# A quantile stage rebuilt around signed counts: half-position clips to -1..1, two count buffers, one difference buffer

## The chip, the core and the metric

The kernel runs on one core of a Trainium2 chip. The metric is device time in microseconds (us), from one execution of the whole program. TensorE does the matmuls (PE; PEld is its weight load), VectorE is DVE, ScalarE is ACT, GpSimd is POOL, and SyncE (SP) issues the DMAs. Each engine works through its own instructions in order, and they meet at semaphores.

## What is computed

Four graph layers run one after the other on 64 graphs of 128 nodes and 64 channels, with a normalization after each. The change is in the third layer, which for every node and channel takes a weighted sum of the 0.25, 0.5 and 0.75 quantiles of the neighbours' values:

```python
vals = jnp.where(valid[..., None], x[:, None, :, :], big)
sv = jnp.sort(vals, axis=2)                  # ragged: m valid neighbours
for tau, wt in zip([0.25, 0.5, 0.75], [0.25, 0.5, 0.25]):
    pos = jnp.clip(tau * (m - 1.0), 0.0)
    lo, hi = floor(pos), ceil(pos)
    agg = agg + wt * (gather(lo) * (1 - frac) + gather(hi) * frac)
```

The kernel gathers nothing. It sorts each channel over all 128 nodes once, with gaps between neighbouring sorted values. For a node i and a sorted value q, the number of neighbours of i at or above (or below) q tells by how much the gap at q enters the quantile: that number, less the wanted position, clipped to an interval of length one, times the gap, summed over q. Counts, clips and sums are the work of this stage.

## The kernel before

`sort_columns` (L818 to L939) sorts 32 pairs of graphs in 16 turns on DVE with max8 and match_replace. ACT copies two graphs side by side into `stage` (L850), PE transposes them into `colp` (L878), and DVE copies them to `rest` and sorts. Then come the gaps, and three bf16 parts of the sorted values (`Sparts`) and of the gaps (`gaps`).

`quantiles` (L950 to L1211) works through 64 graphs in a loop over pairs of graphs. Per graph there are 16 sets of 4 channels and 32 tiles of 2 channels.
- SP copies the graph's sorted values into single rows of `rows`, with 12 DMAs (L997).
- POOL copies the graph's values and gaps to fixed places (L1017 to L1021), DVE does the same for the neighbour matrix `negV` (L1060, L1062). So the matmuls of this stage have fixed addresses.
- PE broadcasts a set's sorted values into `srow` (L1144), DVE compares them with the node values (L1079), PE multiplies the result with the neighbour matrix into `cnt` (L1161, L1165: three quantiles at once, type A tiles; L1167: a bare count, type N), ACT copies `cnt` to `copies` (L1044, L1046), DVE adds the positions for type N (L1092) and clips to 0..1 (L1103), and PE reduces the clips against the gaps into `aggp`, six matmuls of 3 columns a tile (L1178). DVE adds up the three parts once per graph (`keep`, L1084).

The order on each engine is written out by hand. PE does broadcast, count, reduce; the reduction runs `CLIP_LAG` = 6 tiles behind.

A block ends when all its engines are done, and the next block begins then. `home` holds the node values in its first third and the transposed adjacency `adjT` in the rest; only the fourth layer (`gru`, L1399) still reads `adjT` after the second. There PE takes an operand at an address that follows the loop counter.

Of the kernel before, what the change touches and what calls it, by code (L numbers as in the profile page):

```python
# [19 lines left out]
P = 128  # L20
# [798 lines left out]
def sort_columns(nc, t):  # L819
# [3 lines left out]
    with ExitStack() as ctx:  # L823
# [3 lines left out]
        stage = sb("stage", [P, 2, 2 * C], F32)  # L827
        rest = sb("rest", [P, 2, P], F32)
        top = sb("top", [P, 2, P], F32)
# [8 lines left out]
        staged, turned, work, gstaged, gturned, gkept, split = (  # L838
            sem(n) for n in ("staged", "turned", "work", "gstaged", "gturned", "gkept", "split"))
        PER = 2 + 16 * 2 + 15 * 2 + 31 + 2  # L840
        block = ctx.enter_context(nc.Block())

        @block.scalar
        def _(act):
            def body(i, first):
                for p in range(2):
                    if not first:
                        act.wait_ge(turned, 2 * i + p - 1)
                    pair = bass.ds(4 * i + 2 * p, 2)
                    act.copy(stage[:, p].rearrange("k (g c) -> k g c", g=2), t.xs[:, pair]).then_inc(staged, 1)  # L850
            body(0, True)
            with act.Fori(1, TURNS) as i:
                body(i, False)
            act.wait_ge(split, 7)

            def turn(j, p):
                act.wait_ge(gturned, j + 1)
                act.mul(gapT[:, bass.ds(4 * j, 4)], gapp[:, p], 0.25).then_inc(gkept, 1)
            rounds(act, PAIRS // 4, turn)

        @block.gpsimd
        def _(gp):
            gp.wait_ge(split, 2)
# [8 lines left out]
        def _(pe):  # L872
            def body(i, first):
                for p in range(2):
                    pe.wait_ge(staged, 2 * i + p + 1)
                    if not first:
                        pe.wait_ge(work, i * PER - PER + 3)
                    pe.transpose(colp[:, p, 0:P], stage[:, p], t.eye[:]).then_inc(turned, 1)  # L878
            body(0, True)
            with pe.Fori(1, TURNS) as i:  # L880
                body(i, False)
# [60 lines left out]
SETS = C // 4  # L942
TILES = C // 2

TYPE = ["AANAANAANAANAANA"[n % 16] for n in range(TILES)]
CLIP_LAG = 6
ABOVE, COPIES, CLIPS = 4, 4, 8


def quantiles(nc, t):  # L950

    with ExitStack() as ctx:
# [3 lines left out]
        SPAN = C // 4  # L956
        rows = sb("rows", [P, 2, SPAN * P], BF16)
        left = sb("left", [P, 3, P], BF16)
        base = sb("base", [P, 2, 3, P], BF16)
        pos1 = sb("pos1", [P, 2, 3, P], F16)  # L960
        nv = sb("nv", [P, 2, P], BF16)
        xg = sb("xg", [P, 2, C], F32)
        gap1, gap2 = sb("gap1", [P, 2, C, 3], BF16), sb("gap2", [P, 2, C, 3], BF16)
        nil = sb("nil", [P, C, 3], BF16)
        above = sb("above", [P, ABOVE, 4, P], BF16)
        copies = sb("copies", [P, COPIES, 2, 3, P], BF16)
        shifted = sb("shifted", [P, 2, 2, 3, P], BF16)
        clips = sb("clips", [P, CLIPS, 2, 3, P], BF16)
# [3 lines left out]
        set_, set_gp, prep, prep_gp, summed, based, bcast, compared, counted, taken, moved, clipped, reduced, kept = (  # L972
            sem(n) for n in ("set", "set_gp", "prep", "prep_gp", "summed", "based", "bcast", "compared", "counted", "taken",
                             "moved", "clipped", "reduced", "kept"))
        rows_in = [sem(f"rows_in{p}") for p in range(2)]
        MOVES = TYPE.count("N")
        move = [TYPE[:n].count("N") for n in range(TILES)]
# [8 lines left out]
        starts = lambda g: isinstance(g, int) and g == 0  # L986
        ends = lambda i, p: isinstance(i, int) and i == PAIRS - 1 and p == 1

        @block.sync
        def _(sp):  # L990
            def flatten(i, p):
                g = 2 * i + p
                at_least(sp, bcast, (g - 1) * SETS)
                for s in range(3):
                    for q in range(4):
                        at = 64 * p + SPAN * q
                        sp.dma_start(rows[32 * q + s:32 * q + s + 1, p, :].rearrange("o (c k) -> o c k", c=SPAN),  # L997
                                     t.Sparts[at:at + SPAN, s, bass.ds(i, 1), :].rearrange("c o k -> c (o k)")).then_inc(rows_in[p], 16)
            sp.wait_ge(set_, 4)
            flatten(0, 0)  # L1000

            def body(i):
                for p in range(2):
                    if not ends(i, p):
                        flatten(i + p, 1 - p)
            pair_loop(sp, body)

        @block.gpsimd
        def _(gp):
            gp.memset(nil[:], 0.0).then_inc(set_gp, 1)  # L1010
            gp.wait_ge(set_gp, 1)

            def prepare(i, p):
                g = 2 * i + p
                at_least(gp, compared, (g - 1) * SETS)
                at_least(gp, reduced, (g - 1) * TILES)
                gp.tensor_tensor(out=xg[:, p], in0=t.xs[:, bass.ds(g, 1), :].rearrange("p o c -> p (o c)"), in1=nil[:, :, 0],  # L1017
                                 op=ALU.add).then_inc(prep_gp, 1)
# [540 lines left out]
```

## Time and profile before

| what | us |
|---|---|
| median of 3 runs (4181.82 to 4185.9) | 4182.07 |
| the profiled execution | 4184.64 |
| its span, first to last instruction | 4182.9 |
| PE busy / DVE busy / ACT busy in the span | 3257.2 / 3418.6 / 2402.0 |

The profile is of one execution. Its span leaves 1.74 us of the profiled execution's time outside. Busy shares are averages over stages with different limits, so the stages are read one by one. PEclk is the TensorE clock that was granted, 1.00 for 2.4 GHz and 0.50 for 1.2 GHz.

### The profile page before, as it was taken

What the parts mean: (1) busy time and instruction counts of PE and PEld (TensorE: products, weight loads), DVE (VectorE), ACT (ScalarE), POOL (GpSimd) and SP (SyncE); (2) the same over time, 40 slices, a digit from 0 to 9 for tenths busy, and PEclk for the clock granted to TensorE, in tenths of its full rate; (3) what the DMA queues carried; (4) which work ended last, traced back from release to release, by engine and by line L of the source; (5) the groups of instructions that cost most, each with busy time, mean ns of one, the idle gap of its engine ahead of it and who ended that gap; (6) DMA issues with size and microseconds to landing.
All of it is one profiled execution on the core that took longest, in us unless ns stands there. A gap on an engine that the chain in (4) does not pass through costs nothing. (4 is left out here: it accounts for less than half of the span.)

```text
span 4182.9 us, 112578 instructions
## 1 busy us (share of the span) xinstructions
PE 3257.2 (78%) x37664; PEld 2089.5 (50%) x37664; DVE 3418.6 (82%) x7634; ACT 2402.0 (57%) x3490; POOL 415.9 (10%) x562
## 2 busy tenths in 40 slices
PE   5659999999998742000799999999999999998464
PEld 3326666666665532000466666666666666665232
DVE  9649999999996268898899999998998998996434
ACT  5758888888885100000577777777777777775111
POOL 4001111111112121001000000000000000001000
PEclk8879999999997555555899999999999999999676
DMA  4774444444443000000000000000000000000000
GB/s 123 202 194 101 94 98 102 96 94 102 99 93 104 0 1 0 0 0 0 3 3 2 1 2 2 2 2 2 2 2 2 2 2 2 2 2 3 5 0 20
DMA packets 345784, 163.40 MB, mean 39 GB/s; under 512 B 293217, under 2 KB 335010, under 8 KB 345250
## 3 DMA queue, kind: packets, MB, share of 16 engines
q1 hardware_dynamic: 345730, 162.70, 15.6%
q8 instruction: 31, 0.51, 0.1%
q14 instruction: 23, 0.19, 0.0%
HBM read 64.97 MB, written 39.85 MB: 25 GB/s over the span
## 5 line engine op out<-in xcount | busy, mean ns | idle before, releaser
L1044 ACT CAST q_copies<-q_cnt 128x768 bf16<-128x768 f32 x1408 | 1107.8, 799 | 550.6 <-PE q_cnt L1165 489.0
L490 DVE TENSOR_SCALAR cmps<-bank 128x1024 bf16<-128x1024 f32 x768 | 940.8, 1225 | 82.0 <-PE bank L534 42.5
L534 PE MATMUL bank<-home,still 128*128 128x512 bf16 x3072 | 914.8, 379 | 23.7 <-DMA home<-u_rows 22.5
L472 ACT ACTIVATE cmps<-bank 128x1024 bf16<-128x1024 f32 x768 | 787.8, 1026 | 199.3 <-PE bank L534 198.9
L1161 PE MATMUL q_cnt<-q_base,ones 128*128 128x384 bf16 x2816 | 691.6, 327 | 100.4 <-ACT q_copies L1044 68.5
L1079 DVE TENSOR_TENSOR q_above<-q_srow,q_xg 128x512 bf16<-128x512 f32 x1024 | 699.7, 683 | 10.9 <-PE q_srow L1144 8.3
L510 PEld LDWEIGHTS red<-one_v,cmps 128*128 128x128 bf16 x12288 | 526.9, 96 | 351.9 <-issue 0.8
L1165 PE MATMUL q_cnt<-q_nv,q_above 128*128 128x384 bf16 x2816 | 687.1, 326 | 0.0
L1178 PEld LDWEIGHTS q_aggp<-q_gap,q_clips 128*128 128x128 bf16 x12288 | 580.4, 96 | 182.5 <-DVE q_clips L1103 0.6
L1178 PE MATMUL q_aggp<-q_gap,q_clips 128*128 128x3 bf16 x12288 | 593.1, 165 | 0.5 <-DVE q_clips L1103 0.5
L1103 DVE TENSOR_SCALAR q_clips<-q_copies 128x768 bf16<-128x768 bf16 x1408 | 509.6, 366 | 33.9 <-PE q_aggp L1178 20.1
L510 PE MATMUL red<-one_v,cmps 128*128 128x4 bf16 x12288 | 526.2, 165 | 0.6 <-DVE cmps L490 0.3
L1092 DVE TENSOR_TENSOR q_shifted<-q_copies,q_pos 128x768 bf16<-128x768 bf16 x640 | 362.7, 567 | 147.0 <-ACT q_copies L1046 139.4
L1144 PE MATMUL q_srow<-q_rows,pick 128*128 128x512 bf16 x1024 | 392.5, 384 | 45.8 <-DVE q_above L1079 35.6
L1165 PEld LDWEIGHTS q_cnt<-q_nv,q_above 128*128 128x128 bf16 x2816 | 272.9, 97 | 185.1 <-issue 0.5
L1161 PEld LDWEIGHTS q_cnt<-q_base,ones 128*128 128x128 bf16 x2816 | 193.6, 96 | 246.0 <-ACT q_copies L1044 195.2
L1046 ACT CAST q_copies<-q_cnt 128x256 bf16<-128x256 f32 x640 | 241.4, 377 | 14.4 <-PE q_cnt L1167 14.1
L878 PE MATMUL s_colp<-eye,s_stage 128*128 128x128 f32 x32 | 11.0, 446 | 293.9 <-DVE s_rest L910 267.1
L1103 DVE TENSOR_SCALAR q_clips<-q_shifted 128x768 bf16<-128x768 bf16 x640 | 224.8, 351 | 0.0
L534 PEld LDWEIGHTS bank<-home,still 128*128 128x128 bf16 x3072 | 182.4, 96 | 29.3 <-issue 24.1
L1017 POOL TENSOR_TENSOR q_xg<-home,q_nil 128x64 f32<-128x64 bf16 (+1 forms) x64 | 19.7, 308 | 1681.8 <-PE q_aggp L1178 1681.7
L1167 PE MATMUL q_cnt<-q_nv,q_above 128*128 128x128 bf16 x1280 | 175.1, 218 | 0.1
(254 smaller groups left out, 3087.8 us busy)
## 6 DMA issues: line engine op xcount, KB each, us to landing
still<-away SPq DMA_DIRECT2D x128, 384.0 KB
still<-v_rows SPq DMA_DIRECT2D x128, 144.0 KB
weights<-wstage SPq DMA_DIRECT2D x16, 768.0 KB, 6.1
one_v<-weights SPq DMA_DIRECT2D x64, 192.0 KB, 2.8
q_rows<-Sparts SPq DMA_DIRECT2D x768, 4.0 KB, 1.7
u_rows<-ustage SPq DMA_DIRECT2D x16, 576.0 KB, 5.1
v_rows<-vstage SPq DMA_DIRECT2D x16, 576.0 KB, 7.3
home<-u_rows SPq DMA_DIRECT2D x256, 36.0 KB
```

The lines of the kernel that those rows point to most:

```text
L472: act.activation(cmps[:, n % CMPS].rearrange("p l (h j) -> p h l j", h=2), bank[:, n % RING], ACT.Sign).then_inc(signed, 1)
L490: dve.tensor_scalar(cmps[:, n % CMPS].rearrange("p l (h j) -> p h l j", h=2), bank[:, n % RING], 0.0, None, ALU.is_gt).then_inc(compared, 1)
L510: last = pe.matmul(red[:, 4 * h:4 * h + 4], cmps[:, n % CMPS, l], one_v[:, p, h], start=False, stop=True, skip_group_check=True)
L534: last = pe.matmul(bank[:, n % RING, half], still[0:DEPTH[half], p, half, n], moving[0:DEPTH[half], half, c, :, b], start=True, stop=True)
L1044: act.copy(copies[:, n % COPIES].rearrange("p c s i -> p c (s i)"), cnt[:, n % 2, :, 0:3 * P]).then_inc(taken, 1)
L1079: dve.tensor_tensor(out=above[:, s % ABOVE], in0=srow[:, s % 2], in1=x, op=ALU.is_le).then_inc(compared, 1)
L1092: dve.tensor_tensor(out=shifted[:, n % 2], in0=copies[:, n % COPIES, :, 0].unsqueeze(2).broadcast_to([P, 2, 3, P]), in1=pos1[:, p].unsquee ...
L1103: dve.tensor_scalar(clips[:, n % CLIPS], src, 0.0, 1.0, ALU.max, ALU.min).then_inc(clipped, 1)
L1144: pe.matmul(srow[:, s % 2], t.pick[:, q], rows[:, p, c * P:(c + 4) * P], start=True, stop=True).then_inc(bcast, 1)
L1161: pe.matmul(cnt[:, n % 2, h, 0:3 * P], t.ones[:], base[:, p], start=True, stop=False)
L1165: last = pe.matmul(cnt[:, n % 2, h, 0:3 * P], m, nv[:, p].unsqueeze(1).broadcast_to([P, 3, P]), start=False, stop=True)
L1178: last = pe.matmul(aggp[:, p, 3 * c:3 * c + 3], clips[:, n % CLIPS, h, k], (gap2 if k == 1 else gap1)[:, p, c], start=(k == 0), stop=(k == 2))
```

## The change

The unit is now 8 channels (`QUNITS` = 8 a graph), and two units form a group of 16 channels (`GROUPS` = 4 a graph). Per unit:
- `broadcast` on PE: 2 matmuls of 512 columns write the difference of sorted value and node value for 8 channels at once into `diff`, which has one buffer of two banks. The stationary operand holds -1 rows and the node values' three bf16 parts, the moving one the sorted values' parts and one-hot rows.
- `sign` on ACT turns `diff` into -1 or 1 in `above` (two buffers).
- `count` on PE: 8 matmuls of 128 columns into `cnt` (two buffers of two banks).
- `evacuate` on ACT copies `cnt` into the middle of the group's `clips`.
- Once per group on DVE: `shift` writes the two outer quantiles' counts, and `clip` clips all three to -1..1 in place.
- `reduce` on PE: four matmuls of 3 columns a channel (the middle one twice), 6 units behind (`QLAG`), and one matmul of 192 columns a graph for the constant part.

The moving operands of `count` and `reduce` are read in place from `negV` and `gaps`, at addresses that follow the loop counter. `neighbours_of` (the neighbour counts, for DVE's `positions`) is now issued behind the graph's first `count`, and no longer most of a graph earlier; it waits for `kept` as before. POOL has nothing left in this stage, SP has 8 DMAs a graph.

`sort_columns` gains: 12 ACT copies that write the one-hot rows over the place of `adjT`, ahead of the first turn; a copy of `colp` by ACT; the split into three parts on POOL (5 instructions a turn) and 4 DMAs a turn that store them in DRAM. `quantile_out` loads `adjT` again.

```diff
@@ sort_columns
+            for s in range(1, 4):
+                rows = slice(32 * s, 32 * s + 32)
+                one = t.eyeb[rows, rows].unsqueeze(2).broadcast_to([32, 32, P])
+                for b in range(4):
+                    act.copy(t.qmoving[rows, b], one).then_inc(set_, 1)
...
+                link(gp.tensor_tensor(out=xparts[:, q, 0], in0=xcol[:], in1=nil[:], op=ALU.add))
+                link(gp.tensor_tensor(out=xrest[:], in0=xcol[:], in1=xparts[:, q, 0], op=ALU.subtract))
...
-                dve.wait_ge(turned, 2 * i + 2)
-                    count(dve.tensor_copy(rest[:, p], colp[:, p, 0:P]))
+                dve.wait_ge(xkept, 2 * i + 2)
+                    count(dve.tensor_copy(rest[:, p], xcol[:, p]))
@@ quantiles
-        srow = pb("srow", [P, 2, 4, P], F32)
-        cnt = pb("cnt", [P, 2, 2, 512], F32)
+        diff = pb("diff", [P, 8, P], F32)
+        cnt = pb("cnt", [P, 2, 8, P], F32)
...
+            def sign(U, u):
+                act.wait_ge(bcast, U + 1)
+                at_least(act, counted, U - 1)
+                act.activation(above[:, u % 2], diff[:], ACT.Sign, bias=tiny[:, 0:1]).then_inc(signed, 1)
+            def evacuate(U, u):
+                act.wait_ge(counted, U + 1)
+                at_least(act, reduced, U - u % 2 - 2 * GROUPS + 2)
+                act.copy(clips[:, u // 2, 1, 8 * (u % 2):8 * (u % 2) + 8], cnt[:, u % 2]).then_inc(taken, 1)
...
+                        if u + 1 < QUNITS or ahead(g):
+                            sign(U + 1, (u + 1) % QUNITS)
+                        evacuate(U, u)
...
+            def positions(g, p):
                 dve.wait_ge(summed, g + 1)
+                for k, sign in enumerate((-0.5, 0.5)):
+                    dve.tensor_scalar(apart[:, p, k], aggp[:, p, 256:256 + P], sign, sign, ALU.mult, ALU.add).then_inc(based, 1)
+            def shift(G, r, p):
+                dve.wait_ge(taken, 2 * G + 2)
+                dve.tensor_tensor(out=group[:, 0:3:2], in0=centre, in1=apart[:, p].unsqueeze(2).broadcast_to([P, 2, 16, P]),
+                                  op=ALU.add).then_inc(shifted, 1)
+            def clip(G, r):
+                dve.wait_ge(shifted, G + 1)
+                dve.tensor_scalar(group, group, -1.0, 1.0, ALU.max, ALU.min).then_inc(clipped, 1)
...
+                    for r in range(GROUPS):
+                        G = GROUPS * g + r
+                        if r == 0:
+                            positions(g, p)
+                        shift(G, r, p)
+                        if not (first(g) and r == 0):
+                            clip(G - 1, (r - 1) % GROUPS)
+                        if r == 3 and not first(g):
                             keep(g - 1, 1 - p)
...
+            def broadcast(g, i, p, u):
+                at_least(pe, signed, U)
+                for k in range(2):
+                    last = pe.matmul(diff[:, 4 * k:4 * k + 4], still[:, p, half], moving[:, 2 * p + half, at:at + 4],
+                                     start=True, stop=True)
+            def neighbours_of(g, p):
                 at_least(pe, kept, g - 1)
+                pe.matmul(aggp[:, p, 256:256 + P], t.ones[:], t.negV[:, bass.ds(g, 1), :].rearrange("p o k -> p (o k)"),
+            def count(g, u):
+                pe.wait_ge(signed, U + 1)
+                at_least(pe, taken, U - 1)
+                for c in range(8):
+                    last = pe.matmul(cnt[:, u % 2, c], above[:, u % 2, c], t.negV[:, bass.ds(g, 1), :].rearrange("p o k -> p (o k)"),
+            def reduce(g, i, p, u):
+                pe.wait_ge(clipped, GROUPS * g + u // 2 + 1)
...
+                for c in range(8 * u, 8 * u + 8):
+                    gap = t.gaps[:, bass.ds(i, 1), C * p + c, :].rearrange("p o s -> p (o s)")
+                    for k in (0, 1, 1, 2):
+                        last = pe.matmul(aggp[:, p, 3 * c:3 * c + 3], clips[:, u // 2, k, c % 16], gap,
...
+                        if u + 1 < QUNITS:
+                            broadcast(g, i, p, u + 1)
+                        elif ahead(g):
+                            broadcast(g + 1, i + p, 1 - p, 0)
+                        count(g, u)
+                        if u == 0:
+                            neighbours_of(g, p)
+                        if u >= QLAG:
+                            reduce(g, i, p, u - QLAG)
+                        elif not first(g):
+                            reduce(g - 1, i - 1 + p, 1 - p, u - QLAG + QUNITS)
@@ quantile_out
+            sp.dma_start(t.adjT[:], adjT).then_inc(adj_in, 16)
+            sp.wait_ge(adj_in, 16)
```

## Rows read from the trace of the kernel before

**Rows 1.** Windows: us; busy of PE, PEld, DVE, ACT, POOL; PEclk; DMA share; GB/s.
```profile
1632.30:1997.90 365.60, 19.12 (x64) 11.51 (x64) 324.34 (x2045) 12.83 (x40) 17.31 (x8) 0.50 0.00 0
1997.90:3833.30 1835.40, 1684.61 (x20288) 1107.75 (x20288) 1642.20 (x4228) 1289.45 (x2048) 101.45 (x193) 1.00 0.01 2
3833.30:3912.50 79.20, 38.80 (x224) 32.03 (x224) 48.66 (x57) 17.11 (x33) 11.83 (x16) 0.76 0.01 2
```

**Rows 2.** Timeline, ends of the quantile stage: start us, us, instruction, [idle before].
```profile
1997.94 0.26 POOL L1010 MEMSET q_nil<- 128x192 bf16 x1 [22.38 <-POOLq L823]
...
2010.08 1.03 PE L1144 MATMUL q_srow<-q_rows,pick 128*128 128x512 bf16 x2 [8.27 <-DMA q_rows<-Sparts]
...
3832.89 0.36 DVE L1084 TENSOR_REDUCE agg<-q_aggp 128x64 f32<-128x192 f32 x1 [0.40 <-PE q_aggp L1178]
```

**Rows 3.** Waits within 3000 to 3100 us: us in total, times, longest.
```profile
ACT q_copies L1044 <- PE q_cnt L1165: 25.3, 47, 0.7
```

**Rows 4.** Groups on ACT from PSUM: busy us, mean ns, idle before.
```profile
L1044 ACT CAST q_copies<-q_cnt 128x768 bf16<-128x768 f32 x1408 | 1107.8, 799 | 550.6 <-PE q_cnt L1165 489.0
...
L472 ACT ACTIVATE cmps<-bank 128x1024 bf16<-128x1024 f32 x768 | 787.8, 1026 | 199.3 <-PE bank L534 198.9
...
L1283 ACT ACTIVATE m_h<-m_hp,m_b1c 128x512 f32<-128x512 f32 x16 | 11.0, 687 | 21.4 <-PE m_hp L1266 21.4
...
L623 ACT COPY hT<-hTp 128x512 f32<-128x512 f32 x16 | 9.4, 586 | 115.6 <-PE hTp L606 115.6
```

**Rows 5.** DVE: duration ns min/median/max, first and last start; L302: busy us, mean.
```profile
L288 DVE TENSOR_SCALAR away<-pos x8: 426/427/9055, 25.2 to 267.2; 128x1024 bf16 x8
...
L304 DVE TENSOR_TENSOR both<-both,t x8: 691/692/693, 58.8 to 281.2; 128x1024 bf16<-128x1024 bf16 x8
...
L1092 DVE TENSOR_TENSOR q_shifted<-q_copies,q_pos x640: 540/559/682, 2016.1 to 3830.6; 128x768 bf16<-128x768 bf16 x160
L1103 DVE TENSOR_SCALAR q_clips<-q_copies x1408: 342/353/658, 2014.9 to 3832.1; 128x768 bf16<-128x768 bf16 x176
...
L302 DVE TENSOR_TENSOR t<-rank,m 128x1024 bf16<-128x1024 bf16 x8 | 9.8, 1225 | 0.3
```

**Rows 6.** Timeline at clock 1.00: PE, and two copies on ACT.
```profile
801.96 0.59 PE L534 MATMUL bank<-home,still 128*128 128x512 bf16 x2
802.39 0.34 PE L510 MATMUL red<-one_v,cmps 128*128 128x4 bf16 x8
802.59 0.59 PE L534 MATMUL bank<-home,still 128*128 128x512 bf16 x2
...
3000.72 0.28 PE L1167 MATMUL q_cnt<-q_nv,q_above 128*128 128x128 bf16 x2
...
3005.09 1.53 ACT L1044 CAST q_copies<-q_cnt 128x768 bf16<-128x768 f32 x2 [0.71 <-PE q_cnt L1165]
...
3831.03 1.05 PE L1178 MATMUL q_aggp<-q_gap,q_clips 128*128 128x3 bf16 x36
```

**Rows 7.** Register instructions recorded for lines with an address that follows the loop.
```profile
L1398 PEldq FUSED_REGOPS  x28: 64/64/85, 3960.3 to 4138.2; - x28
...
L1060 DVEq FUSED_REGOPS  x60: 57/69/82, 2083.8 to 3760.0; - x60
```

**Rows 8.** PE at clock 0.50 (timeline), and windows of 2 us in the fourth layer.
```profile
313.25 3.57 PE L534 MATMUL bank<-home,still 128*128 128x512 bf16 x8 [22.45 <-DMA home<-u_rows]
...
3944.00:3946.00 2.00, 0.94 (x6) 1.00 0.00 0
...
3948.00:3950.00 2.00, 1.13 (x3) 0.50 0.00 0
```

**Rows 9.** Sort's ACT copy from SBUF, a stage DMA, and the load of adjT.
```profile
L850 ACT COPY s_stage<-home x32: 293/298/298, 1632.3 to 1891.2; 128x128 f32 x30, 128x128 f32<-128x128 f32 x2
...
L997 SPq DMA_DIRECT2D q_rows<-Sparts x768: 524/525/1317, 2000.6 to 3774.8; - x192
...
home<-in_adjT SPq DMA_DIRECT2D x1, 4096.0 KB, 18.6
```

More of the change, by code:

```diff
@@ L848, in body @@
                         act.wait_ge(turned, 2 * i + p - 1)
-                    pair = bass.ds(4 * i + 2 * p, 2)
                     act.copy(stage[:, p].rearrange("k (g c) -> k g c", g=2), t.xs[:, pair]).then_inc(staged, 1)
-            body(0, True)
-            with act.Fori(1, TURNS) as i:
-                body(i, False)
+                for p in range(2):
+                    act.wait_ge(turned, 2 * i + p + 1)
+                    if p == 0 and not (known(i) and i == 0):
+                        act.wait_ge(work, (i - 1) * PER + 1 + 2)
+                        act.wait_ge(xsplit, XPER * i)
+                    act.copy(xcol[:, p], colp[:, p, 0:P]).then_inc(xkept, 1)
@@ L854, in _ @@
+            turns(act, body)
             act.wait_ge(split, 7)
@@ L872, in _, with body @@
         def _(pe):
-            def body(i, first):
+            def body(i, q):
                 for p in range(2):
                     pe.wait_ge(staged, 2 * i + p + 1)
-                    if not first:
-                        pe.wait_ge(work, i * PER - PER + 3)
+                    if not (known(i) and i == 0):
+                        pe.wait_ge(xkept, 2 * i + p - 1)
                     pe.transpose(colp[:, p, 0:P], stage[:, p], t.eye[:]).then_inc(turned, 1)
-            body(0, True)
-            with pe.Fori(1, TURNS) as i:
-                body(i, False)
+            turns(pe, body)
             def turn(j, p):
@@ L939, in _ @@
             link(dve.tensor_copy(t.gaps[:, :, :, 2], resid[:]))
[L942 to L947, printed above, removed]
+QUNITS = C // 8
+GROUPS = QUNITS // 2
+QLAG = 6
 def quantiles(nc, t):
@@ L984, in pair_loop @@
             body(PAIRS - 1)
-        starts = lambda g: isinstance(g, int) and g == 0
-        ends = lambda i, p: isinstance(i, int) and i == PAIRS - 1 and p == 1
+        first = lambda g: known(g) and g == 0
+        ahead = lambda g: not known(g) or g + 1 < B
         @block.sync
         def _(sp):
[L991 to L1018, printed above, removed]
-                gaps = t.gaps[:, bass.ds(i, 1), C * p:C * p + C, :].rearrange("p o c s -> p (o c) s")
-                gp.tensor_tensor(out=gap1[:, p], in0=gaps, in1=nil[:], op=ALU.add).then_inc(prep_gp, 1)
-                gp.tensor_tensor(out=gap2[:, p], in0=gaps, in1=gaps, op=ALU.add).then_inc(prep_gp, 1)
-            prepare(0, 0)
-            def body(i):
-                for p in range(2):
-                    if not ends(i, p):
-                        prepare(i + p, 1 - p)
-            pair_loop(gp, body)
@@ L1030, in _, with fetch @@
-        @block.scalar
-        def _(act):
+            def fetch(g, i, p):
+                at_least(sp, bcast, (g - 1) * QUNITS)
+                for half in range(2):
+                    at = C * p + 32 * half
+                    sp.dma_start(still[32:P, p, half], t.x_rows[bass.ds(g, 1), :, 32 * half:32 * half + 32].rearrange("o s c k -> (o s) c k")).then_inc(rows_in[p], 16)
+                    for s in range(3):
+                        sp.dma_start(moving[s:s + 1, 2 * p + half].rearrange("o c q -> o c q"),
+                                     t.Sparts[at:at + 32, s, bass.ds(i, 1), :].rearrange("c o q -> c (o q)")).then_inc(rows_in[p], 16)
@@ L1032, in body @@
+            fetch(0, 0, 0)
             def body(i):
@@ L1065, in positions @@
[L1065 to L1079 removed]
+            dve.memset(four[:], 4.0).then_inc(set_, 1)
@@ L1106, in _ @@
-            positions(0, 0)
-            compare(0, 0, 0)
-            compare(0, 0, 1)
             def body(i):
@@ L1180, in reduce @@
                 last.then_inc(reduced, 1)
-            pe.wait_ge(set_, 4)
-            neighbours_of(0, 0)
-            for s in range(3):
-                broadcast(0, 0, s)
+            pe.wait_ge(set_, 2)
+            broadcast(0, 0, 0, 0)
             def body(i):
```

252 lines of the change are left out of this document (100 added, 152 removed).

## The prediction

> **What bounds the kernel now.** I first read the windows by stage. The quantile stage lasts 1835.4 us of 4182.9, from its first instruction at 1997.94 to the last `keep`, which ends at 3833.25 [rows 1, 2]. In it PE is busy 1684.6 us and DVE 1642.2, ACT only 1289.5 [rows 1]. Then I read the waits: in 100 us ACT waits 25.3 us for PE [rows 3]. So PE and DVE together bound the stage, at 92% and 89%, and ACT has room. The reader is to see that such a stage moves only if both get less work; and that ACT, which gets more, may be next.
>
> **The work of one unit.** A graph has 8 units of 8 channels. All terms below are for a unit or a group of two.
>
> ACT. PSUM to SBUF copies take 586 ns for 512 elements and 799 for 768 [rows 4], 0.832 ns an element, so 1024 take 1012. `sign` is like L472, 1026 for 1024 elements, plus a bias from memory: 687 against 586 at 512 elements [rows 4] makes 101, together 1127. Two back to back overlap by 0.07 (two copies of 799 take 1.53 [rows 6]). Unit: 1.13 + 1.01 - 0.14 = 2.00 us.
>
> DVE. `shift` is 4096 results of bf16 addition. 768 take 559 and 1024 take 692 [rows 5], 0.52 ns each, so 4096 take 2.29 us. `clip` is 6144: 768 take 353, 1024 take 427 [rows 5]; the slope of 0.29 gives 1.9 us, and a constant part like that of `shift` (0.16) leaves 0.26 an element and 1.75; I take 1.75. With ACT's overlap for each, a group costs 3.9 us, 1.95 a unit. `keep` adds 0.35 [rows 2] and `positions` some 0.6 a graph. DVE did 5 kinds of passes; the compare is gone to ACT, and long instructions save their constant part.
>
> PE. At clock 1.00 two matmuls of 512 columns take 0.43 us and 8 small pairs 0.20 (starts 801.96, 802.39, 802.59); 36 pairs of the reduction take 1.05, less 0.165 for the last one's own length: 25.3 ns a pair; pairs of 128 columns are 0.06 apart [rows 6]. Differences 0.43, count 8 x 0.057 = 0.46, reduction 32 x 0.0255 = 0.82: 1.71 us. But now the moving operands follow the loop. Such a line has register instructions of 64 ns, 28 for L1398, which has 14 turns of two addresses in the loop: one for each new address. L1060 has 60, one a graph, and the three instructions behind it that read the same place have none [rows 7]. So `count` pays about one, `reduce` one for each of 8 channels: 0.51 us. Its issue then takes 8 x (0.064 + 4 x 0.026) = 1.34 us. This is partly hidden: while PE streams the differences and the counts (0.89 us), its queue can be filled ahead (about 0.5 us of issue with the waits). Unit: about 1.85 to 1.95. Bounds of this cost: 0, and 64 ns ahead of each matmul (a rival).
>
> So ACT at 2.0 would set the pace, DVE and PE just below: 8 x 2.0 = 16.0 us a graph, against 1835/64 = 28.7 before.
>
> **The wait that the order adds.** In graph g PE issues, behind the first count, `neighbours_of(g)`, which waits for keep(g - 2). DVE runs that one at the end of graph g - 1, behind `shift` and `clip` of its last group. Before, this matmul was issued at tile 18 of the graph ahead and its `keep` at tile 10, long done. Now all of PE's work is queued behind it: the reductions, and the next differences, without which ACT has no `sign`. Let X be the end of that `keep`, and follow the loop once round:
> - X to the next shift: `neighbours_of` 0.06, reduction 1.33, differences 0.60 until the last result, hop 0.1, sign 1.13, copy of the graph's second unit 0.93, hop 0.06: about 4.2 us. DVE is idle save for `positions`.
> - three more groups at ACT's pace of 2 x 2.0: 12.1 us with hops, until the last shift starts.
> - shift 2.2, clip 1.7, keep 0.35: 4.25 us until the next X.
>
> That is 20.6 us a graph. PE stands still for about 4.3 us of it, from the end of the first count to the `keep`.
>
> **TensorE's clock.** In the stage before it was 1.00 throughout [rows 1]. In the fourth layer it is 1.00 in a stretch in which PE does little (0.94 of 2 us) and 0.50 four us later [rows 8], and `quantile_out`, with PE busy 38.8 of 79.2 us, has a mean of 0.76 [rows 1]. So I expect a stall of 4.3 us a graph to bring it down each time. At 0.50 a matmul of 512 columns takes (3.57 - 0.55)/7 = 0.43 us instead of 0.216 [rows 8]; the reduction hardly changes, as its issue sets it. A unit's PE work is then 0.86 + 0.86 + about 1.0 = 2.7 us, above ACT. I take some 4.5 us of work per graph at 0.50 (an estimate: with the stall's own low part that is a mean near 0.85, between the 0.76 and the 1.00): 0.4 us more in the chain behind X, and about 0.7 for one and a half slow units. 21.7 us a graph. Bounds: 20.6 if it never falls, 25.4 if it never rises (8 x 2.74, and 3.5 for what is left of the stall).
>
> The Trainium skill, page "TensorE: Matmul & The Clock Gate", section "A second HAM failure mode: psum-queue depth-cycling", tells of a kernel whose groups of matmuls wait a little for PSUM each round, and whose clock went to and fro for it. By the trace the clock held at 1.00 through such small waits in this stage. By the page it would go to and fro in all of the new one, which has one buffer for the differences; that is the second rival.
>
> **The stage.** Ahead of the first difference: 12.1 us before [rows 2], less 4 of 12 DMAs at 0.525 [rows 9] and a memset of the rows; 7 to 10, I take 8. 64 x 21.7 = 1389, and 3 for the ends. 1400 us in place of 1835.4: -435. In steady state 8 DMAs x 0.525 = 4.2 us of issue a graph [rows 9] lie beside 21.7.
>
> **Around it.** The 12 one-hot copies stand on ACT ahead of the first turn of the sort, with DVE waiting: 4096 elements from SBUF, 298 + 3968 x 0.832 = 3.6 us each by L850 [rows 9], 3.5 at pitch: +42. The extra copy of the first `colp` costs +1; later ones are done a turn ahead. POOL's split is 5 instructions in a turn of 23 us and covered. It could hold DVE back, as a POOL instruction stretches a clip from 353 to 658 ns [rows 5]; but the sorting instructions read one operand, so I take 0, bound +60. The reload of `adjT` takes 18.6 us [rows 9] within the 79.2 us of `quantile_out` [rows 1], which doesn't read it: 0. If that cover were gone, it would cost 18.6.
>
> **Sum** in the profiled execution: 4182.9 - 435 + 43 = 3790.9 span, +1.7 outside = 3792.6. That execution was 2.6 above the median of the runs shown, so 3792 is high by that at most. Predicted 3792 us.
>
> **Rivals.**
> 1. Clock at 0.50 for most of the stage, 25.4 us a graph: 3792 + 64 x 3.7 = 4029. For it: only 0.9 of 2 us of a unit stream columns. Against: PE with its short matmuls is busy nearly all the time between stalls. Chance 0.14, with all cases in between.
> 2. Slower: a register instruction ahead of each of the 32 reduction matmuls, as the address is written anew for each. Issue is then 32 x 0.090 = 2.9 us, a unit 3.35 on PE, a graph 30.1 with the stall: 3792 + 64 x 8.4 = 4330. It decides from 27.9 us a graph, where the stage is as long as before less the 43 of the sort; that is a unit of 3.1 on PE. For it: no row shows bf16 matmuls with such addresses. Against: L1060's neighbours [rows 7]. Chance 0.07.
> 3. DVE doesn't pack the strided `shift`: 1225 against 692 ns at 1024 elements as in L302, so 4.4 us, 6.0 a group, 28.6 a graph: 4233. Against: L1092 has the same broadcasts and packs [rows 5]. Chance 0.04.
> 4. The change doesn't add the stall (the `keep` comes earlier than I read it, or queues give way): 16.7 a graph, 3472. Chance 0.05.
> 5. The stall, but a full clock and hidden registers: 19.9 a graph, 3677. Chance 0.10.
>
> The Trainium skill, same page, section "Wait — 56ns, not 53.3ns?", gives about 62 ns for a matmul that the sequencer decodes itself. The trace's 25.3 ns speaks against that for fixed addresses. Were the new ones decoded so, a reduction would be 32 x 0.062 = 2.0 us, and by that estimate the time would lie near 4100.
>
> **Chances.** Forecast 0.60, the rivals as given. Faster by over 0.2% (what a measurement of this kernel can tell from no change): 0.60 + 0.14 + 0.05 + 0.10 = 0.89, of which I leave 0.01 for the same; slower 0.11. The range reaches down to rival 5 and up to rival 1: 3660 to 4040. It leaves out rivals 2, 3 and 4, 0.16.
>
> **What would show it.** After: PE idle before `neighbours_of`'s matmul, released by the `keep`'s reduce, some 64 times 4 us; PEclk of the stage between 0.75 and 0.95; ACT instructions of 1.13 and 1.01 us; DVE's of 2.29 and 1.75; a sort that begins DVE's work 43 us late. Register instructions at the reduction's line: 8 a unit, and not 32. It is wrong if PE never stands at that matmul, if the pairs of the reduction are more than 42 ns apart on average, or if DVE's shift is over 2.4 us.

## The result and the profile after

The changed kernel takes 3812.09 us, median of four runs (3803.02 to 3817.45), against 4182.13 before on the same chip: a ratio of 0.9111, 95% interval 0.9092 to 0.9130. The profiled execution is the one of 3803.02 us, with a span of 3801.2; the sum of the prediction was 3790.9 for that span.

The windows by stage, the same as in [rows 1]: sort, quantile stage, `quantile_out`.

```profile
1629.70:2036.50 406.80, 18.96 (x64) 11.68 (x64) 322.98 (x2045) 61.01 (x84) 87.87 (x91) 0.50 0.04 8
2036.50:3448.30 1411.80, 1122.54 (x21632) 890.17 (x21632) 1056.80 (x706) 1008.57 (x1024) 0.04 (x1) 0.76 0.02 5
3448.30:3532.40 84.10, 42.64 (x224) 35.00 (x224) 48.51 (x57) 17.09 (x33) 12.20 (x16) 0.72 0.13 52
```

The quantile stage got 423.6 us shorter (435 were predicted), the sort 41.2 longer (43), and `quantile_out` 4.9 longer (0). The parts of the kernel that the change leaves alone are 4.2 us shorter in this execution, so the span is 10.3 us above the sum. In the stage no engine is busy all the time any more: PE for 80% of it, DVE 75%, ACT 71%, where PE had 92% and DVE 89%. And the clock, 1.00 before, has a mean of 0.76. The groups of the stage (busy us, mean ns, idle before and what ended it):

```profile
L1093 DVE TENSOR_TENSOR q_clips<-q_clips,q_apart 128x4096 bf16<-128x4096 bf16 x256 | 586.3, 2290 | 318.1 <-ACT q_clips L1061 318.1
L1056 ACT ACTIVATE q_above<-q_diff,q_tiny 128x1024 bf16<-128x1024 f32 x512 | 577.6, 1128 | 413.9 <-PE q_diff L1133 413.9
L1061 ACT CAST q_clips<-q_cnt 128x1024 bf16<-128x1024 f32 x512 | 522.5, 1021 | 0.0
...
L1099 DVE TENSOR_SCALAR q_clips<-q_clips 128x6144 bf16<-128x6144 bf16 x256 | 448.8, 1753 | 0.0
```

The four long instructions have the lengths worked out from [rows 4, 5]: 2290, 1128, 1021 and 1753 ns. ACT stands for PE, and DVE for ACT. Who stands at a wait of the order, by the waits:

```profile
ACT q_above L1056 <- PE q_diff L1133: 413.9, 255, 28.3
DVE q_clips L1093 <- ACT q_clips L1061: 318.1, 187, 3.6
PEld q_aggp L1140 <- DVE agg L1104: 266.5, 62, 4.4
PE q_aggp L1140 <- DVE agg L1104: 255.9, 62, 4.3
```

That is the added wait: 62 times, 4.1 us each. One graph from one `keep` to the next, on the timeline:

```profile
3000.93 0.61 PE L1148 MATMUL q_cnt<-negV,q_above 128*128 x8
3005.65 0.29 PE L1140 MATMUL q_aggp<-negV,ones 128*128 x1 [4.11 <-DVE agg L1104]
3005.87 1.16 PE L1161 MATMUL q_aggp<-gaps,q_clips 128*128 x32
3006.90 1.01 PE L1133 MATMUL q_diff<-home,qstill 128*128 128x512 bf16 x2
...
3009.46 1.01 PE L1133 MATMUL q_diff<-home,qstill 128*128 128x512 bf16 x2
...
3019.54 0.59 PE L1133 MATMUL q_diff<-home,qstill 128*128 128x512 bf16 x2
...
3005.24 0.35 DVE L1104 TENSOR_REDUCE agg<-q_aggp 128x192 f32 x1
...
3010.00 2.29 DVE L1093 TENSOR_TENSOR q_clips<-q_clips,q_apart 128x4096 bf16<-128x4096 bf16 x1 [3.53 <-ACT q_clips L1061]
...
3007.95 1.11 ACT L1056 ACTIVATE q_above<-q_diff,q_tiny 128x1024 bf16<-128x1024 f32 x1 [4.70 <-PE q_diff L1133]
```

The `keep` ends at 3005.59, the next shift starts at 3010.00: 4.41 us. Behind the stall a unit is 2.56 us long (differences at 3006.90 and 3009.46), and this is PE: its pairs of 512 columns take 1.01 us, where they take 0.59 at 3019.54. The windows say why (last but two: PEclk), for four whole graphs, from `keep` to `keep`:

```profile
2918.98:2941.18 22.20, 17.97 (x338) 14.30 (x338) 16.51 (x13) 15.83 (x16) 0.00 (x0) 0.73 0.02 4
2941.18:2962.39 21.21, 16.73 (x338) 13.43 (x338) 16.51 (x12) 15.74 (x16) 0.00 (x0) 0.82 0.02 5
2962.39:2983.50 21.11, 16.55 (x338) 13.13 (x338) 16.51 (x12) 15.63 (x16) 0.00 (x0) 0.82 0.02 5
2983.50:3005.24 21.74, 17.27 (x338) 13.71 (x338) 16.51 (x12) 15.73 (x16) 0.00 (x0) 0.81 0.02 5
```

The clock has two levels, 1.2 and 2.4 GHz, so a graph of 22.20 us with a mean of 0.73 was at the lower one for 2 x 0.27 x 22.20 = 12.0 us, one of 21.11 with 0.82 for 7.6. Over 60 graphs read in this way, the mean is 21.94 us a graph, 10.7 of them at the lower level. All four have the same 16.51 us of DVE, and the longer a graph is, the more of it lies at the lower level.

### The profile page after: what moved, and what is told of

It reads as the page before. It is cut to its first block and busy times, and to the rows that moved or that the text cites. A ratio compares the mean times of both kernels' runs of the same rounds, so it can differ in the third digit from the quotient of the medians.

```text
span 3801.2 us, 104296 instructions
## 1 busy us (share of the span) xinstructions
PE 2692.4 (71%) x39008; PEld 1870.0 (49%) x39008; DVE 2831.4 (74%) x4112; ACT 2167.8 (57%) x2510; POOL 384.8 (10%) x452
## 5 line engine op out<-in xcount | busy, mean ns | idle before, releaser
L1093 DVE TENSOR_TENSOR q_clips<-q_clips,q_apart 128x4096 bf16<-128x4096 bf16 x256 | 586.3, 2290 | 318.1 <-ACT q_clips L1061 318.1
L1056 ACT ACTIVATE q_above<-q_diff,q_tiny 128x1024 bf16<-128x1024 f32 x512 | 577.6, 1128 | 413.9 <-PE q_diff L1133 413.9
L1061 ACT CAST q_clips<-q_cnt 128x1024 bf16<-128x1024 f32 x512 | 522.5, 1021 | 0.0
L1161 PE MATMUL q_aggp<-gaps,q_clips 128*128 (+1 forms) x16384 | 516.7, 166 | 4.5 <-DVE q_clips L1099 4.3
L1161 PEld LDWEIGHTS q_aggp<-gaps,q_clips 128*128 128x128 bf16 x16384 | 505.2, 101 | 11.4 <-DVE q_clips L1099 5.2
L1099 DVE TENSOR_SCALAR q_clips<-q_clips 128x6144 bf16<-128x6144 bf16 x256 | 448.8, 1753 | 0.0
L1148 PEld LDWEIGHTS q_cnt<-negV,q_above 128*128 128x128 bf16 x4096 | 351.2, 118 | 189.9 <-issue 120.9
L1133 PE MATMUL q_diff<-home,qstill 128*128 128x512 bf16 x1024 | 399.1, 481 | 42.1 <-DMA home<-Sparts 28.0
L1148 PE MATMUL q_cnt<-negV,q_above 128*128 (+1 forms) x4096 | 394.9, 253 | 0.0
L1140 PE MATMUL q_aggp<-negV,ones 128*128 (+1 forms) x64 | 18.1, 284 | 255.9 <-DVE agg L1104 255.9
L448 POOL TENSOR_TENSOR part<-sums 128x192 f32<-128x192 f32 x64 | 34.3, 535 | 1084.1 <-ACT sums L463 1084.1
```

Source lines behind the costliest of these rows:

```text
L1056: act.activation(above[:, u % 2], diff[:], ACT.Sign, bias=tiny[:, 0:1]).then_inc(signed, 1)
L1061: act.copy(clips[:, u // 2, 1, 8 * (u % 2):8 * (u % 2) + 8], cnt[:, u % 2]).then_inc(taken, 1)
L1093: dve.tensor_tensor(out=group[:, 0:3:2], in0=centre, in1=apart[:, p].unsqueeze(2).broadcast_to([P, 2, 16, P]), op=ALU.add).then_inc(shifte ...
L1099: dve.tensor_scalar(group, group, -1.0, 1.0, ALU.max, ALU.min).then_inc(clipped, 1)
L1133: last = pe.matmul(diff[:, 4 * k:4 * k + 4], still[:, p, half], moving[:, 2 * p + half, at:at + 4], start=True, stop=True)
L1148: last = pe.matmul(cnt[:, u % 2, c], above[:, u % 2, c], t.negV[:, bass.ds(g, 1), :].rearrange("p o k -> p (o k)"), start=True, stop=True)
```

## The experiments

My theory: the `keep` closes a ring through PE (about 20 us a graph at a full clock), and the stall brings the clock down, which adds the rest. Rivals: the clock falls anyway, as PE streams columns for part of a unit only; the ring isn't what sets the graph; the PSUM buffers are.

**Taking the wait away (early).** The sum moves ahead of the `keep` that reads the same bank; `keep` waits for it, and the reduction for the `keep` before.

```diff
-                        if u == 0:
+                        if u == 0 and first(g):
                             neighbours_of(g, p)
...
+                        if u == QLAG - 1 and ahead(g):
+                            neighbours_of(g + 1, 1 - p)
```

> The sum for a graph's positions is made behind the last reduction of the graph two before it in the same PSUM bank, ahead of the keep that reads that bank, so that PE no longer waits for a keep. Theory (the stall sets the ring, and the clock falls because of the stall): PE never stands long, the clock stays at 1.00, and DVE's 16.5 us of work a graph set the pace: 64 x 16.7 + 11 = 1080 us of stage in place of 1412, 3480 us in all. Rival A (the clock falls because PE streams columns for only part of a unit, with or without a stall): it stays at 0.50, a unit is 2.56 us of PE, 20.5 a graph, 3725 us. Rival B (the ring was not what set the graph): 3780 or more.

Measured: 3501.55 us, ratio 0.8367 (0.8353 to 0.8381). The stage:

```profile
2038.30:3146.30 1108.00, 1036.11 (x21632) 840.04 (x21632) 1047.68 (x707) 1003.27 (x1024) 0.10 (x1) 0.89 0.03 6
```

303.8 us less for one wait. DVE is busy 95% and sets the pace. Rival B falls. Rival A falls as it stood, but has a part: behind the first graph PE never waits over 0.9 us, and still the clock is at 0.89, not at 1.00. The graph takes 17.05 us where 16.7 were expected; the 19 graphs (of 60) without time at the lower level take 16.70. What brings the clock down there, without the long wait, stays open.

**The same from DVE's side (keepup).** PE's order stays, `keep` moves.

```diff
+                        if r == 3 and not first(g):
+                            keep(g - 1, 1 - p)
                         shift(G, r, p)
                         if not (first(g) and r == 0):
                             clip(G - 1, (r - 1) % GROUPS)
-                        if r == 3 and not first(g):
-                            keep(g - 1, 1 - p)
```

> DVE's keep of the graph before stands ahead of the last group's shift in place of behind its clip; PE's order is that of the change. Theory (the ring goes through that keep): the last of its reductions ends in unit 5, the shift waits for unit 7's copy, so the keep ends 4 us earlier, PE's wait ahead of the neighbours' matmul is gone, and the time is that of the kernel in which PE's matmul was moved, 3501 within 15. Rival (what helped there was where PE's matmul stands, not the wait): 3780 or more.

Measured: 3507.97 us (3493.45 to 3517.64). PE's wait for the `keep`:

```profile
PE q_aggp L1140 <- DVE agg L1104: 1.2, 4, 0.4
```

1.2 us in place of 255.9, and the stage is 1107.8 us, as with the other edit. Two edits on two engines take the same ring apart: it is the wait that cost the time, and not where PE's matmul stands.

**Half of the stall (u1).**

```diff
-                        if u == 0:
+                        if u == 1:
                             neighbours_of(g, p)
```

> The same sum stands one unit later, behind the second count; it still waits for the same keep. Theory: from the end of the keep to the next shift there lie then only this matmul and the positions, 0.8 us instead of 4.2, as both copies that the shift needs are done before; the ring is 17.3 us a graph at a full clock, and PE stands about 2.3 us a graph instead of 4.1. 3520 us if 2.3 us are too short to bring the clock down, up to 3620 if it falls for part of each graph. Rival A (low clock without regard to the stall): 20.5 us a graph, 3725 us or more. Rival B: no change, 3810.

Measured: 3658.76 us (3650.27 to 3661.70), above both. PE's waits and the stage:

```profile
PE q_aggp L1140 <- DVE agg L1104: 104.0, 62, 2.2
```

```profile
2038.50:3300.00 1261.50, 1128.36 (x21632) 900.39 (x21632) 1058.61 (x706) 1011.78 (x1024) 0.07 (x1) 0.77 0.02 5
```

PE stands 1.7 us a graph in place of 4.1, and the graph is 2.4 us shorter (19.54). But the clock is where it was, 0.77. So with two fifths of the stall the clock was as low as with all of it.

The clock isn't the whole of the miss. The three graphs with the least time at the lower level (3.5 us) still take 18.79 us, and the ring was expected to be 17.3. One graph, from the `keep` to its last shift:

```profile
3003.78 0.35 DVE L1104 TENSOR_REDUCE agg<-q_aggp 128x192 f32 x1
3005.09 2.29 DVE L1093 TENSOR_TENSOR q_clips<-q_clips,q_apart 128x4096 bf16<-128x4096 bf16 x1
...
3019.29 2.29 DVE L1093 TENSOR_TENSOR q_clips<-q_clips,q_apart 128x4096 bf16<-128x4096 bf16 x1
```

The first shift starts 0.96 us after the `keep`, as expected (0.8). But from it to the last shift it takes 14.2 us here, and 13.6 in those three graphs, where the forecast for the change had 12.1: the units behind it still have to wait for PE's reduction and differences behind the stall.

**Filling the stall (filler).** Matmuls of 128 columns ahead of the wait; as they begin sums in a bank in which others are being added up, the quantile sums are changed.

```diff
+                for _ in range(64):
+                    pe.matmul(aggp[:, 1 - p, 384:384 + P], t.ones[:], t.negV[:, 0], start=True, stop=True, skip_group_check=True)
                 at_least(pe, kept, g - 1)
```

> 64 matmuls of 128 columns on columns of PSUM that nobody reads stand ahead of the waiting matmul, 64 x 0.057 = 3.6 us of the 4.1 us stall; the stall's place and its wait stay. Theory (the stall alone brings the clock down): the clock stays at 1.00, the ring is 20.0 us a graph without the slow units, 1295 us of stage, 3695 us in all. Rival A (the clock falls anyway): the fillers then take 6.8 us, 2.7 more than the stall, and the time is 3812 + 64 x 2.7 = 3985 us.

Measured: 3934.19 us (3927.68 to 3947.38), between the two. PE's waits, and the DMA queues of the stage:

```profile
PE q_diff L1133 <- issue: 99.4, 29, 3.7
PE q_cnt L1150 <- issue: 46.1, 29, 2.3
```

```profile
q8 instruction: 281, 4.60, 1.3%
```

In every second graph, once in a turn of the loop, PE stands 3.4 and then 1.6 us (means of 29) at no semaphore while the instruction queue moves data (281 packets and 4.60 MB; 16 packets and 0.26 MB within the stage of the kernel with the early sum). Such a stand brings the clock down, and the next fillers take 6.2 us. In the graph without it (the neighbours' matmul at 3006.95 and again at 3026.91) the fillers take 3.74 us and the graph 19.96, at a clock of 1.00. So the run decides nothing between the two, and was made again with fewer instructions.

```diff
+                for _ in range(14):
+                    pe.matmul(aggp[:, 1 - p, 384:384 + P], t.eye[:], t.xs[:, 0:2].rearrange("p g c -> p (g c)"),
+                              start=True, stop=True, skip_group_check=True)
                 at_least(pe, kept, g - 1)
```

> 14 matmuls of 128 f32 columns (some 0.22 us each at a full clock, 3.0 us together) ahead of the waiting matmul, in place of 64 of bf16: few enough instructions not to lengthen the loop by much. In the run with 64, in every second graph PE stood 5.2 us at no wait while the instruction queue moved data, and the graph without that took 19.96 us at a clock of 1.00. Theory (instruction loading ate the gain there; a PE that works through the stall keeps its clock): no such idle time, mean clock of the stage at or above 0.88, 20.0 to 20.5 us a graph, 3690 to 3725 us. Rival A (the fillers don't hold the clock): they take 6 us in a stall of 4.1, 3930 us. They begin sums in a bank in which others are being added up, so the quantile sums are changed.

Measured: 3734.29 us (3723.55 to 3746.01), ratio 0.8904. The stage, and the instruction queue:

```profile
2039.40:3368.70 1329.30, 1190.89 (x23170) 1031.23 (x23424) 1055.04 (x706) 1002.04 (x1024) 0.05 (x1) 0.95 0.02 5
```

```profile
q8 instruction: 16, 0.26, 0.1%
```

The `keep` is still waited for, but PE works in most of the stall (it stands for 0.9 us a graph), and the clock is 0.95. That takes 82.5 us off the stage, which the clock had cost at least. The other 221.3 us down to 1108.0, 3.5 us a graph, are in the main the ring's own; this stage and that of early both have some time at the lower level left in them. The graphs with less than 2 us at the lower level (35 of 60) take 20.1 us, against 16.7 for those of early: 3.4 for the ring alone.

**The other allocation (swap).** Two buffers for the differences, one for the counts.

```diff
-        diff = pb("diff", [P, 8, P], F32)
-        cnt = pb("cnt", [P, 2, 8, P], F32)
+        diff = pb("diff", [P, 2, 8, P], F32)
+        cnt = pb("cnt", [P, 8, P], F32)
...
-                at_least(pe, signed, U)
+                at_least(pe, signed, U - 1)
...
-                at_least(pe, taken, U - 1)
+                at_least(pe, taken, U)
```

> The other way round than the change: two PSUM buffers for the differences and one for the counts, the same order of work on every engine. Theory (the stage is set by the ring through the keep, and by PE's 2.56 us in a slow unit): neither buffer is on the path, 3812 us within 15. Rival B (the second count buffer matters, as a count would now wait for the copy of the one before): 3850 us or more. Rival C (a second difference buffer lets signs run ahead in the stall): 3780 or less.

Measured: 3828.17 us (3818.12 to 3840.12), ratio 0.9149 (0.9123 to 0.9174), which overlaps with the change's own interval. Its waits:

```profile
PE q_aggp L1140 <- DVE agg L1104: 214.0, 62, 3.6
PE q_cnt L1148 <- ACT q_clips L1061: 51.5, 151, 0.9
```

The stall stays, and the new wait of the counts for ACT takes 0.8 us a graph. That is 16 us above the change's 3812, one more than the 15 that the theory allowed: by the new wait, the counts' buffer isn't quite off the path. It is neither rival B's 3850 nor rival C's 3780. Which of the two has the second buffer matters little, while the ring costs 304.

**Register instructions (fixed).** The reduction reads fixed addresses, those of the first pair of graphs, so its sums are others.

```diff
-                    gap = t.gaps[:, bass.ds(i, 1), C * p + c, :].rearrange("p o s -> p (o s)")
+                    gap = t.gaps[:, 0, C * p + c, :]
```

> The reduction reads its gaps at fixed addresses (those of the first pair of graphs), so it needs no register instructions; its sums are others for that. Prediction's step (8 x 0.064 = 0.51 us a unit, hidden only in part): where PE's 2.56 us set the pace, in half of the units, up to 0.25 us less each, 64 us in all. Rival, by the trace (32 pairs in 0.95 us at a full clock, with the registers already done): 0 within 10 us.

Measured: 3741.27 us (3738.86 to 3766.89), 71 less. That is near the 64 of the expectation, but by luck, as the time isn't where it was put. Behind the stall, ACT's first `sign` and the next:

```profile
2924.35 1.11 ACT L1056 ACTIVATE q_above<-q_diff,q_tiny 128x1024 bf16<-128x1024 f32 x1 [4.43 <-PE q_diff L1133]
...
2926.91 1.11 ACT L1056 ACTIVATE q_above<-q_diff,q_tiny 128x1024 bf16<-128x1024 f32 x1 [0.54 <-PE q_diff L1133]
```

The two are 2.56 us apart, as in the changed kernel (its differences at 3006.90 and 3009.46): a unit at the lower clock gained nothing, where up to 0.25 had been expected. ACT's wait behind the stall is 4.43 us and was 4.70, so the chain behind the `keep` is 0.27 us shorter. In graphs with about the same time at the lower clock the gain is 0.2 to 0.5 us, and graphs with little of it get more frequent (length in us, count in brackets):

```
at the lower clock   changed kernel   fixed addresses
6 to 8 us            21.12 (15)       20.67 (46)
8 to 10              21.75 (19)       21.29 (7)
10 to 12             22.14 (8)        21.95 (7)
12 to 16             22.73 (18)       none
all                  21.94, low 10.7  20.89, low 7.7
```

Whether the eight instructions also cost in a unit that waits for nothing was left to the same edit on top of the early sum:

> The earlier sum for the positions, and the reduction at fixed addresses, which changes its sums. On the change alone fixed addresses gave 71 us: 0.27 us a graph in the chain behind the keep (ACT stood 4.70 us for the differences there, and 4.43 without the register instructions), and fewer microseconds at the low clock. Theory (what they cost is the part behind a wait, where nothing is queued ahead, and its echo in the clock): without the wait DVE sets the pace, and 3501.5 falls by 20 us or less. Rival (eight register instructions cost PE time in every unit): again by some 70, 3430, or down to DVE's 64 x 16.5 us of work, 3465.

Measured: 3501.64 us (3500.87 to 3518.14), against 3501.55 without the edit; the stage is 1110.5 us, against 1108.0. As DVE sets the pace in both, the time alone doesn't show what PE pays. The reductions do. With register instructions (early), one behind a wait and one with work queued ahead:

```profile
3011.55 1.13 PE L1163 MATMUL q_aggp<-gaps,q_clips 128*128 x32 [0.29 <-DVE q_clips L1099]
...
3013.43 0.95 PE L1163 MATMUL q_aggp<-gaps,q_clips 128*128 x32
```

Without them (early_fixed):

```profile
3011.32 0.96 PE L1163 MATMUL q_aggp<-gaps,q_clips 128*128 128x3 bf16 x32 [0.94 <-DVE q_clips L1099]
...
3013.01 0.95 PE L1163 MATMUL q_aggp<-gaps,q_clips 128*128 128x3 bf16 x32
```

So they cost nothing where PE has work queued, and 0.17 us in a reduction behind this wait. Their 71 us came with the stall. 0.27 us a graph, 17 us in all, lie in the chain behind the `keep`. Most of the rest goes with the time at the lower level, 7.7 us a graph for 10.7; why the clock rose earlier there isn't shown.

**The sort (hot).** ACT's one-hot copies move behind its work for the first three turns.

```diff
-                    act.copy(t.qmoving[rows, b], one).then_inc(set_, 1)
+                    hots.append((t.qmoving[rows, b], one))
...
+            for i in range(4):
+                body(i, i % 2)
+                for out, one in hots[4 * i:4 * i + 4]:
+                    act.copy(out, one).then_inc(set_, 1)
```

> ACT's 12 one-hot copies stand behind its work for the first three turns of the sort (four behind each) in place of ahead of the first turn. Theory (all of their 42.4 us lay on the path, as DVE waits for the first copy of x; a turn is 23 us and ACT's share of it small): -42 us, 3770. Rival (they only push DVE's start, but POOL's memset or the DMAs of the first split come late then): -28 or less.

Measured: 3780.19 us (3774.72 to 3787.91), 32 less; the sort takes 375.6 us in place of 406.8. Of the 42 expected, ten are missing, and the timeline has them:

```profile
1631.55 13.74 POOL L908 MEMSET home<- 32x16384 bf16 x1 [32.18 <-POOLq L670]
...
1632.94 12.51 DVE L969 COPY s_rest<-s_xcol 128x128 f32<-128x128 f32 x2 [1.20 <-ACT s_xcol L891]
```

DVE's first two copies take 12.51 us in place of 0.93: they end at 1645.45, 0.16 us after POOL's memset. In the changed kernel the memset ran beside ACT's one-hot copies, before DVE had anything to copy.

**Both (both).** The early sum and the later one-hot copies.

> The earlier sum for the positions and the later one-hot copies together. They lie in different stages, so the gains add: 3501.5 - 42 = 3459 us.

Measured: 3475.09 us (3470.78 to 3500.13), 16 above the 3459 expected, ten of which are those of the memset. The stage takes 1107.9 us.

**All three (best3).** As before, and POOL's memsets of `qmoving` and `qstill` stand behind its first split:

```diff
+                if known(i) and i == 0:
+                    gp.memset(t.qmoving[0:32], 0.0).then_inc(set_gp, 1)
+                    gp.memset(t.qstill[:], -1.0).then_inc(set_gp, 1)
```

> The earlier sum for the positions, the later one-hot copies and the later memsets together: 3501.5 - 42 = 3459 us; with the rival of the run before, 3475.

(The rival meant is that the memset delays DVE just as long in its new place.) Measured: 3468.16 us (3460.84 to 3488.78), ratio 0.8258 (0.8231 to 0.8285): the fastest version here. The profiled execution is the one of 3488.78:

```profile
1633.00:1998.20 365.20, 19.10 (x64) 11.70 (x64) 323.87 (x2046) 61.46 (x84) 87.94 (x91) 0.50 0.04 9
1998.20:3127.10 1128.90, 1056.06 (x21632) 852.14 (x21632) 1048.74 (x706) 1005.65 (x1024) 0.06 (x1) 0.87 0.03 6
```

The sort is back at 365.2 us, as long as before the change (365.6), so all 41.6 are gained. Its first turn:

```profile
1634.30 0.93 DVE L970 COPY s_rest<-s_xcol 128x128 f32<-128x128 f32 x2 [1.21 <-ACT s_xcol L891]
...
1638.31 13.74 POOL L922 MEMSET home<- 32x16384 bf16 x1
...
1640.58 0.28 DVE L979 MATCH_REPLACE8 s_rest<-s_top,s_rest 128x128 f32<-128x128 f32 x1
```

DVE's copies take 0.93 us again, and its sorting instructions keep their 0.28 us beside the memset, so the rival falls. The stage was 21 us longer in this execution, at a clock of 0.87 for 0.89. The median is 6.9 us below that of both; the fastest runs of the two are 9.9 apart.

**The reload of adjT (noadj).** The two lines of the transfer and its wait are left out.

> Without the reload of adjT, so that the layers behind it compute with other data. quantile_out took 84.1 us in place of 79.0. Theory (those 5 us come from a low clock at its start and slower first rounds, not from the transfer): 84 us again, 3812 in all. Rival (the transfer of 2 MB beside the loading of its weights makes them late): 79 us, 3807.

One execution: 3808.19 us. The first matmul of `quantile_out` waited 6.63 us for its weights in place of 7.58 (6.29 before), but the stage took 85.1 us. The rest of the 4.9 us is the clock: on the timeline of the changed kernel the four products `m_hp` of a round take 2.07 us in the first four rounds (rounds some 4.6 us apart) and 1.13 from the fifth on (2.7 apart), before the change in the first two only. Two rounds more of 1.9 us, and 1.3 at the start, are 5.2. Without the transfer, in this one execution, five rounds were slow, so the 0.95 us gained at the start were lost again to one more slow round. The transfer costs about 1 us, and where the clock rises decides the rest.

## Why the prediction came out where it did

The time was predicted as 3792 and is 3812; the stage as 1400 and is 1411.8. Of the 20 us, 10 are in the span, and in 9 the profiled execution differs from the median. The steps in turn:

- **The bound before.** PE's and DVE's work fell by 562 and 585 us, and the stage by 424. A stage with two engines at 90% did give way when both got less work, and what was left over is idle time at one wait.
- **ACT and DVE per unit.** Right to 1%: 1128, 1021, 2290 and 1753 ns. Two ACT instructions overlap by 0.11 and not by 0.07, so a unit of ACT is 1.90 us and not 2.00 (two signs start at 3020.17 and 3022.08).
- **The added wait.** Right: 62 stalls of 4.1 us (4.3 predicted), with the chain of 4.41 us behind them (4.2 and 0.4 for the clock). early and keepup show its price, 304 us of stage; rival 4 had put it at 320 (3792 less 3472), of which 3.9 us a graph at a full clock, where filler2 and early differ by 3.4.
- **The register instructions.** This step failed in its size. They are there, 3780 of them, 7.9 a unit in the 60 graphs of the loop, at 46 ns and not 64. But "0.51 us, partly hidden" was put on each unit of PE, 1.85 to 1.95 us for 1.71. The reductions show 0 where PE has work queued, at either level of the clock (fixed, early_fixed), and fixed 0.27 a graph behind the `keep`.
- **The clock.** This step failed too, the other way. "Some 4.5 us of work per graph at 0.50", a mean near 0.85 (6.5 us of 21.7 at the lower level) and +1.1 us a graph were predicted; it was 10.7 us of a graph, a mean of 0.76 and, from 20.1 to 21.94, +1.8. I had let the clock rise again soon after PE had work. In the traces it stayed down for almost 13 us in which PE never paused (3005.65 to 3018.50 has 0.50). There is a slip in the sum, too: one and a half units at 2.74 in place of 2.00 are 1.1 us, and not 0.7, which would have made it +1.5 and the time 3818. The unit at 0.50 was 2.56, and not 2.74.
- **How these cancel.** The full-clock ring came out at 20.1, not 20.6; the clock's share at 1.8, not 1.1: 21.94 against 21.7, and 64 x 0.24 = 15 us, of which a start of 6.9 us in place of 8, and shorter graphs at both ends, give some back. By filler2's graphs at a full clock, the 0.5 lie in the chain behind the `keep` (3.96 us for 4.2) and in the three groups at ACT's pace (11.90 for 12.1). A stage right to 1% is luck in so far as it rests on two misses of opposite sign.
- **The sort.** 41.2 for 43. The cover that I named for POOL's split was the right kind of question asked at the wrong instruction: not the split but the memset holds DVE, and it was hidden behind the one-hot copies.
- **quantile_out.** The prediction put the whole stage at 0. For the reload of `adjT` that held to 1 us; the term that it left out is the low clock at the stage's start: +4.9.
- **The rivals.** The clock rival (4029) erred on its premise: half of the time was at 0.50 and not most. Rival 3 fell with `shift` at 2290 ns. Rival 5, the stall at a full clock, had 19.9 us a graph; where the clock held, in filler2, it was 20.1. The rival "register instruction ahead of each of the 32" fell at the count of 3780. Rival 4, no stall, at 3472, is what early made: 3501.55; some 22 of the 29 us between them are its clock (17.05 us a graph for 16.70).

Of the rules of the Trainium skill that the prediction drew on: in the page "TensorE: Matmul & The Clock Gate", section "A second HAM failure mode: psum-queue depth-cycling", groups of matmuls that cycle through PSUM and idle a little make the clock go to and fro. The prediction calls this the second rival; in its list it is the first. The clock does go to and fro here. But the step from 0.89 to 0.76 is the wait for the `keep`, with the same buffers, and with two difference buffers (swap) it is 0.77. Whether short waits make the 0.89 was not tested. For matmuls that the sequencer decodes itself (section "Wait — 56ns, not 53.3ns?") the estimate was near 4100 us; the 32 pairs of a reduction in 0.95 us, with register instructions among them (3013.43 in early), speak against it.

## What to carry to other kernels

When an order of work is written by hand, follow each wait of the in-order engine once round the whole pipeline before judging the work per unit: here one small matmul, 0.06 us of work, closed a ring that cost 304 us, and moving either end of it by some units took it away. A stall on TensorE is paid more than once, as the clock and the hidden costs of issue come due behind it (the register instructions, 71 us with the stall and 0 without). And an instruction that delays nobody may be covered by another that you are about to move: look who runs beside it first.

## What the runs showed of the hardware

- PE standing for 1.7 us a graph (2.2 at most) went with the same mean clock (0.77) as 4.1 us (0.76); with PE at work in most of the stall it was 0.95, and without the stall 0.89.
- Register instructions for addresses (46 ns, eight to 32 pairs of matmuls) cost nothing while PE has work queued, and 0.17 to 0.27 us behind a wait.
- 64 more matmuls in a graph made PE stand 5.0 us once a turn of the loop, with the instruction queue moving 4.60 MB in the stage. The Trainium skill, page "Runtime: NRT & Kernel Launch", section "Instruction fetch mechanics", says that a sequencer fetches its instructions ahead in order, and that a jump outside what it holds makes it wait for a fetch; the stands here lie once in a turn, which agrees with that.
- DVE's copy of 128x128 f32 stood for 12.5 us beside POOL's memset, and its sorting instructions did not when the memset lay beside them. The Trainium skill, page "SBUF — State Buffer", section "Who interferes with whom", has it that a DVE copy in its two-port mode and a GpSimd instruction share a port that the first one holds for its whole length; the trace agrees, as the memset had begun 1.4 us earlier and the copies ended 0.16 us after it.
